# First loads in another order, first keys by pieces of 250 columns, low splits on VectorE, and six matmuls on ones ahead

### What is the reference?

```python
Q = (hidden_states @ Wq.T + bq).reshape(B, L, NH, HD)
K = (vision_features @ Wk.T + bk).reshape(B, Vn, NH, HD)
Vv = (vision_features @ Wv.T + bv).reshape(B, Vn, NH, HD)
scores = jnp.einsum('blhd,bvhd->bhlv', Q, K) / np.sqrt(HD).astype(np.float32)
mask = (attention_mask != 0)[:, None, None, :]
scores = jnp.where(mask, scores, -jnp.inf)
attn = jax.nn.softmax(scores, axis=-1)
ctx = jnp.einsum('bhlv,bvhd->blhd', attn, Vv).reshape(B, L, H)
attn_out = ctx @ Wo.T + bo
x = hidden_states + attn_out
mu = jnp.mean(x, axis=-1, keepdims=True)
var = jnp.mean(jnp.square(x - mu), axis=-1, keepdims=True)
return (x - mu) / jnp.sqrt(var + 1e-05) * ln_g + ln_b
```

### What was edited?

The value weights of the first half are loaded third, ahead of context pieces 2 to 5. The first keys are projected for 250 context rows as each piece comes, two pieces into one bank; the first two pieces are followed by the values of the first 500 rows, then come keys 2 to 5. All low parts of the first entry are made on VectorE. Six matmuls on a tile of ones come first, their result is overwritten. The mask is staged in another place, and two waits of ScalarE stand later.

```diff
             sp.wait_ge(wk_loaded[0], 16)
-            load_piece(0, 2)
-            load_piece(0, 3)
+            sp.dma_start(wv_raw[:, 0], wvT[:, 0]).then_inc(wv_loaded[0], 16)
             sp.dma_start(const_sb[:, :], constants).then_inc(consts_loaded, 16)
-            sp.dma_start(wv_raw[:, 0], wvT[:, 0]).then_inc(wv_loaded[0], 16)
-            load_piece(0, 4)
-            load_piece(0, 5)
-            sp.dma_start(mask_i, maskT).then_inc(mask_loaded, 16)
+            for i in range(2, NP):
+                load_piece(0, i)
+            sp.dma_start(mask_i, maskT.rearrange("b (c n) -> b c n", c=6)).then_inc(mask_loaded, 16)
...
+            pe.wait_ge(warm_set, 1)
+            for _ in range(WARM):
+                nc.tensor.matmul(ps_rows[0:PW, 0, 0:HW], warm[:, 0:PW], warm, start=True, stop=True)
+
+            def project_first_k(i):
+
+                q, half = divmod(i, 2)
+                pe.wait_ge(c_hi_ready, i + 1)
                 pe.wait_ge(wk_lo_ready, 1)
-                if bank_taken(0, "k", q):
+                if half == 0 and bank_taken(0, "k", q):
                     pe.wait_ge(*bank_taken(0, "k", q))
-                bank = part_bank(0, "k", q)[:, 0:SQ]
-                keys = slice(q * SQ, (q + 1) * SQ)
+                bank = part_bank(0, "k", q)[:, half * SP_:(half + 1) * SP_]
+                keys = slice(i * SP_, (i + 1) * SP_)
                 for k in range(KT):
                     nc.tensor.matmul(bank, wk_hi[:, 0, k], c_hi[:, k, keys], start=(k == 0), stop=False)
                     nc.tensor.matmul(bank, wk_lo[:, 0, k], c_hi[:, k, keys], start=False, stop=False)
-                for i in (2 * q, 2 * q + 1):
-                    pe.wait_ge(*low_split(0, i))
+                pe.wait_ge(*low_split(0, i))
                 for k in range(KT):
                     mm = nc.tensor.matmul(bank, wk_hi[:, 0, k], c_lo[:, k, keys], start=False, stop=(k == KT - 1))
-                mm.then_inc(kproj_done, 1)
+                if half:
+                    mm.then_inc(kproj_done, 1)
+
+            def project_first_v():
+
+                pe.wait_ge(wv_hi_ready, 1)
+                bank = part_bank(0, "v", 0)
+                for c in range(2):
+                    keys, cols = slice(c * SC, (c + 1) * SC), slice(c * DH, (c + 1) * DH)
+                    for k in range(KT):
+                        nc.tensor.matmul(bank[0:SC, cols], c_hi[:, k, keys], wv_hi[:, 0, k],
+                                         start=(k == 0), stop=False, skip_group_check=True)
+                        nc.tensor.matmul(bank[0:SC, cols], c_lo[:, k, keys], wv_hi[:, 0, k],
+                                         start=False, stop=False, skip_group_check=True)
+                pe.wait_ge(wv_lo_ready, 1)
...
             project_first_k(0)
             project_first_k(1)
-            project_v(0, 0, 8)
-            project_first_k(2)
+            project_first_v()
             project_v(0, 8, 16)
+            for i in range(2, NP):
+                project_first_k(i)
             project_q()
             project_v(0, 16, 24)
...
+            nc.vector.memset(warm, 1.0).then_inc(warm_set, 1)
...
             split_lo(0)
             split_lo(1)
-            split_lo(3)
-            dve.wait_ge(consts_loaded, 16)
-            evict_k_lo(0, 0)
             dve.wait_ge(wv_hi_ready, 1)
             nc.vector.tensor_tensor(wv_lo[:, 0], wv_raw[:, 0], wv_hi[:, 0].bitcast(F32),
                                     ALU.subtract).then_inc(wv_lo_ready, 1)
-            evict_k_lo(0, 1)
-            split_lo(5)
+            dve.wait_ge(consts_loaded, 16)
+            evict_k_lo(0, 0)
+            for i in range(2, NP):
+                split_lo(i)
             dve.wait_ge(mask_loaded, 16)
             nc.vector.tensor_scalar(mask_bias, mask_i, 0, MASKED, ALU.is_equal, ALU.mult).then_inc(mask_ready, 1)
             nc.vector.tensor_copy(ident_r[:, :], ident[:, 0:PW]).then_inc(ident_ready, 1)
+            evict_k_lo(0, 1)
             evict_k_lo(0, 2)
...
-            split_lo(0, 2)
-            split_lo(0, 4)
             pool.wait_ge(consts_loaded, 16)
```

More of the change, by code:

```diff
@@ L40 @@
 EPS = 1e-5
+WARM = 6
 MASKED = -3.0e38
@@ L115, in build_program @@
         v_flat = v_sb[:, :, :].rearrange("p c n -> p (c n)")
-        mask_bias = v_flat[0:B, 3 * D:3 * D + S]
+        mask_bias = v_sb[0:B, 0:6, DH:DH + S // 6]
         mask_i = mask_bias.bitcast(I32)
@@ L119, in build_program @@
         q_raw = att
+        warm = p_sum[:, 0].rearrange("p j n -> p (j n)")
         q_flat = q_nat[:, :, :, :, :].rearrange("p s g b l -> p (s g b l)").bitcast(F32)
@@ L153, in build_program @@
         consts_set = sem("consts_set")
+        warm_set = sem("warm_set")
         ones_cleared = sem("ones_cleared")
@@ L206, in build_program @@
         LAST = T - 1
-        LO_V = (0, 1, 3, 5)
         def piece(b, i):
@@ L221, in low_split @@
             if b == 0:
[L222 to L225, removed]
+                return c_lo_ready_v, i + 1
+            return c_lo_ready, (b - 1) * NP + i + 1
         def parts(t):
             if t == 0:
-                return ("k", 0), ("k", 1), ("v", 0), ("k", 2), ("v", 1), ("v", 2)
+                return ("k", 0), ("v", 0), ("v", 1), ("k", 1), ("k", 2), ("v", 2)
             return ("k", 0), ("k", 1), ("k", 2), ("v", 0), ("v", 1), ("v", 2)
@@ L303, in _ @@
             sp.wait_ge(rows_set, 1)
-            sp.dma_start(kk[100:100 + B, 0].bitcast(F32), mask_bias).then_inc(mask_loaded, 16)
+            sp.dma_start(kk[100:100 + B, 0].bitcast(F32).rearrange("b (c n) -> b c n", c=6),
+                         mask_bias).then_inc(mask_loaded, 16)
             for j in range(NJ):
-                sp.dma_start(kk[KR:KR + 1, j].bitcast(F32), mask_bias[0:1]).then_inc(mask_row_loaded[j], 16)
+                sp.dma_start(kk[KR:KR + 1, j].bitcast(F32).rearrange("b (c n) -> b c n", c=6),
+                             mask_bias[0:1]).then_inc(mask_row_loaded[j], 16)
             sp.wait_ge(mask_loaded, 32)
@@ L383, in project_v @@
                     if step % 8 == 0:
-                        if t == 0 and n == 0:
-                            pe.wait_ge(wv_lo_ready, 1)
                         if t == 2 and n == 0:
@@ L506, in add_residual @@
                 nc.tensor.matmul(out_banks[1][0:TR, :], ident[0:TR, 0:TR], y[0:TR, 1], start=False, stop=False)
-            def project_first_k(q):
-                for i in (2 * q, 2 * q + 1):
-                    pe.wait_ge(c_hi_ready, i + 1)
+            pe.wait_ge(warm_set, 1)
[4 more added lines that the diff above has]
+                pe.wait_ge(c_hi_ready, i + 1)
                 pe.wait_ge(wk_lo_ready, 1)
-                if bank_taken(0, "k", q):
+                if half == 0 and bank_taken(0, "k", q):
                     pe.wait_ge(*bank_taken(0, "k", q))
-                bank = part_bank(0, "k", q)[:, 0:SQ]
-                keys = slice(q * SQ, (q + 1) * SQ)
+                bank = part_bank(0, "k", q)[:, half * SP_:(half + 1) * SP_]
+                keys = slice(i * SP_, (i + 1) * SP_)
                 for k in range(KT):
@@ L519, in project_first_k @@
                     nc.tensor.matmul(bank, wk_lo[:, 0, k], c_hi[:, k, keys], start=False, stop=False)
-                for i in (2 * q, 2 * q + 1):
-                    pe.wait_ge(*low_split(0, i))
+                pe.wait_ge(*low_split(0, i))
                 for k in range(KT):
                     mm = nc.tensor.matmul(bank, wk_hi[:, 0, k], c_lo[:, k, keys], start=False, stop=(k == KT - 1))
-                mm.then_inc(kproj_done, 1)
+                if half:
[11 more added lines that the diff above has]
+                pe.wait_ge(wv_lo_ready, 1)
+                for c in range(2):
+                    keys, cols = slice(c * SC, (c + 1) * SC), slice(c * DH, (c + 1) * DH)
+                    for k in range(KT):
+                        mm = nc.tensor.matmul(bank[0:SC, cols], c_hi[:, k, keys], wv_lo[:, 0, k],
+                                              start=False, stop=(k == KT - 1), skip_group_check=True)
+                mm.then_inc(vproj_done, 1)
             project_first_k(0)
             project_first_k(1)
-            project_v(0, 0, 8)
-            project_first_k(2)
+            project_first_v()
             project_v(0, 8, 16)
+            for i in range(2, NP):
+                project_first_k(i)
             project_q()
@@ L704, in evict_v @@
                     act.wait_ge(pv_done, t - 2)
-                if t == 0 and n == 1:
+                if t == 1 and n == 0:
+                    act.wait_ge(c_lo_ready_v, NP)
+                if t == 2 and n == 0:
                     act.wait_ge(mask_loaded, 32)
@@ L709, in evict_v @@
                         act.wait_ge(mask_row_loaded[j], 16)
-                if t == 1 and n == 0:
-                    act.wait_ge(c_lo_ready, 2)
-                    act.wait_ge(c_lo_ready_v, len(LO_V))
                 c = (g % 2) * 2 * NV + 2 * n
@@ L747, in _ @@
             split_hi(0, 1)
```

(16 more changed lines are left out.)

### What did one profiled run look like?

How to read it: one execution, slowest core, us unless ns; L and a number is a source line. 1 busy time by engine, 2 the same in 40 slices (tenths; PEclk the granted TensorE clock), 3 DMA queues, 4 the chain that set the end, 5 groups by cost and what they waited for, 6 DMA issues and landing times.

```text
span 477.9 us, 10892 instructions; the slowest of 8 cores (475.6 to 477.9 us)
## 1 busy us (share of the span) xinstructions
PE 461.4 (97%) x4606; PEld 417.9 (87%) x4606; DVE 354.0 (74%) x405; ACT 207.6 (43%) x396; POOL 81.3 (17%) x59
## 2 busy tenths in 40 slices
PE   1999999999999999999999999999999999999995
PEld 1898989989898998989899898989999898989973
DVE  2545797767876876787787678767877787777975
ACT  3544543465433344365534433355544334334433
POOL 5303000053200000033400000024500000020073
PEclk9999999999999999999999999999999999999999
DMA  7977534448265641549344551738525662543601
GB/s 206 300 194 193 114 83 98 104 84 215 50 141 120 163 99 42 115 92 227 73 101 99 172 125 29 146 75 191 136 63 119 190 146 50 106 90 73 145 1 40
DMA packets 20480, 57.47 MB, mean 120 GB/s; under 512 B 9352, under 2 KB 9480, under 8 KB 20176
## 3 DMA queue, kind: packets, MB, share of 16 engines
q1 hardware_dynamic: 20432, 56.78, 51.4%
HBM read 18.28 MB, written 0.46 MB: 39 GB/s over the span
## 4 chain that ended last, share of the span: by engine, by line
PE 94%; DVE 2%; DMA 2%; ACT 1%; issue 0%; SPq 0%; DVEq 0%; ACTq 0%
PE ps_keys L436 16%; PE ps_rows L414 10%; PE ps_o L457 8%; PE ps_v L394 6%; PE ps_k L370 6%; PE ps_v L396 6%; PE ps_v L395 6%; PE ps_k L371 6%; PE ps_k L372 6%; PE ps_k L394 3%; PE ps_k L395 3%; PE ps_k L396 3%; PE ps_v L370 3%; PE ps_v L372 3%; PE ps_v L371 3%; DMA raw_sb<-ctxT 2%
## 5 line engine op out<-in xcount | busy, mean ns | idle before, releaser
L907 DVE TENSOR_REDUCE p_sum_sb<-p_ring_sb 125x112 f32<-125x1344 f32 x60 | 154.9, 2582 | 58.1 <-ACT p_ring_sb L730 56.8
L895 DVE TENSOR_REDUCE ps_rows<-ps_rows 112x1 f32<-112x1500 f32 x64 | 110.3, 1724 | 11.6 <-PE ps_rows L414 11.6
L730 ACT ACTIVATE p_ring_sb<-ps_keys 125x448 f32<-125x448 f32 x191 | 97.2, 543 | 36.2 <-PE ps_keys L436 34.5
L436 PEld LDWEIGHTS ps_keys<-qt_sb,kk_sb 99*125 99x125 f32 x764 | 97.6, 188 | 6.7 <-issue 1.2
L436 PE MATMUL ps_keys<-qt_sb,kk_sb 99*125 99x112 f32 x764 | 100.4, 267 | 0.1
L394 PE MATMUL ps_v<-wv_hi_sb,c_hi_sb 128*125 128x256 f32 x248 | 70.7, 285 | 0.0
L396 PE MATMUL ps_v<-wv_hi_sb,c_lo_sb 128*125 128x256 f32 x248 | 69.8, 281 | 0.0
L395 PE MATMUL ps_v<-wv_lo_sb,c_hi_sb 128*125 128x256 f32 x248 | 69.6, 281 | 0.0
L1080 POOL TENSOR_TENSOR qt_sb<-q_sb,const_sb 96x448 fp32r<-96x448 f32 x16 | 14.9, 930 | 293.2 <-PE ps_keys L436 276.8
L414 PE MATMUL ps_rows<-kk_sb,qt_sb 97*112 97x500 f32 x192 | 56.8, 404 | 0.0
L1068 POOL TENSOR_TENSOR c_lo_sb<-raw_sb,c_hi_sb 128x1000 fp32r<-128x1000 f32 x19 | 40.9, 2152 | 59.6 <-ACT c_hi_sb L689 59.6
(11 more groups left out here) (111 smaller groups left out, 659.1 us busy)
## 6 DMA issues: line engine op xcount, KB each, us to landing
kk_sb<-k_hi_sb SPq DMA_DIRECT2D x128, 187.5 KB, 3.3
kk_sb<-k_lo_sb SPq DMA_DIRECT2D x64, 187.5 KB, 3.1
raw_sb<-ctxT SPq DMA_DIRECT2D x21, 500.0 KB, 6.7
v_sb_sb<-ctxT SPq DMA_DIRECT2D x3, 500.0 KB, 10.4
p_ring_sb<-wvT SPq DMA_DIRECT2D x2, 512.0 KB, 13.5
p_ring_sb<-wqT SPq DMA_DIRECT2D x1, 1024.0 KB, 14.4
wo_out_sb<-woT SPq DMA_DIRECT2D x1, 1024.0 KB, 7.1
q_sb<-q_nat_sb SPq DMA_DIRECT2D x36, 28.0 KB, 1.9
```

The lines of the kernel that those rows point to most:

```text
L436: mm = nc.tensor.matmul(key_bank(n)[0:SC, c * PW:(c + 1) * PW], kk[0:KR + 3, j, at:at + SC], q, start=True, stop=True)
L730: nc.scalar.activation(p_ring[0:SC, u % NPR, i * SH:(i + 1) * SH], key_bank(n)[0:SC, 0:SH * PW].rearrange("p (c n) -> p c n", c=SH), ACT.E ...
L895: nc.vector.tensor_reduce(m, ps_rows[0:PW, :, 0:SQ], AX.XY, ALU.max).then_inc(raw_max_ready, 1)
L907: nc.vector.tensor_reduce(p_sum[0:SC, t % 2, j], p_ring[0:SC, u % NPR].rearrange("p c n -> p n c"), AX.X, ALU.add).then_inc(sum_ready, 1)
```

### What were the times without the change?

| | |
|---|---|
| median of 3 executions | 480.62 us (480.25 to 482.54) |
| the profiled execution | 479.97 us, span 477.9 us on its slowest core |
| spans of the cores | 475.6 to 477.9 us |
| TensorE matmul busy | 461.4 us (97%) |
| VectorE busy | 354.0 us (74%) |
| ScalarE busy | 207.6 us (43%) |
| GpSimd busy | 81.3 us (17%) |
| TensorE's share of the chain that ended last | 94% |

### What did the forecast say?

TensorE was taken to bound the kernel, without later slack. From 8.9 us, 14.2 us of work ends at 23.1, 4.2 us earlier; with full clock on some cores only and 0.5 us for value weights, gain near 2.6: 478.0 us, range 476.2 to 480.3.

### Faster or slower?

Slower: a run takes 0.88% more time than it did.

| | before | after |
|---|---|---|
| median time (10 executions each) | 481.28 us | 484.93 us (483.12 to 489.49) |
| ratio after / before | | 1.0088, 95% interval 1.0069 to 1.0108 |
| quotient of the two medians | | 1.0076 |
| profiled execution | 479.97 us, span 477.9 us | 485.9 us, span 484.1 us |
| mean span of the eight cores, profiled execution | 477.2 us | 481.1 us |

The change makes the kernel 0.9% slower (0.8% by the medians alone). Executions in which one die ran some per cent longer at a lower clock are left out of every time, ratio and mean in this document. The opening does get shorter, as forecast; what it gains is lost again, and more with it, around 40 us.

The account below looks back on a forecast made before the run.

Parts of the forecast that it names:

- The opening's gain: Opening, up to the query projection: earlier keys and a shorter value weights' wait, a gain near 2.6 us.
- The value weights' wait: TensorE's last gap in the opening, 0.55 us, for the value weights' low part; closing it was to give 0.5 us.
- a low clock was to cost some 3 us: Opening: if the clock stays low about as long as before, some 3 us are lost and the gain is 1.3 us.
- the forecast's own 5 against 2.7 us: Opening: the first twelve matmuls run at 1.2 GHz and cost about 5 us instead of 2.7.
- its sum of 14.2 us: Work before the query projection at full clock: 36 times 0.23 us for keys and 48 times 0.123 us for values.
- kept to the end since TensorE has no later slack. The later steps shift together with it.: After the opening: the gain near 2.6 us lasts to the kernel's end, with all later steps earlier too.
- The rival for a slower time: VectorE's six low splits, up to 1.81 us each, delay TensorE and score rows: 2 us lost, 482.6 us; chance 0.05.

### Why was the prediction wrong?

**The opening's gain came out as forecast, in part by luck.** The forecast was a gain of 2.6 us by an earlier start, a higher clock in the first keys and a shorter wait for the value weights. The query projection starts at 24.0 us on the mean of the cores, against 26.6 us before: 2.6 us, and 3.4 us on the slowest core. The parts were not as forecast. The six matmuls on ones were thought to end some 3 us before the first context piece comes, with full clock only on some cores; each stands as two records in the trace, on core 1 the six lasted until the first keys at 8.44 us, and the first keys ran at the full clock on all eight cores. On core 1 they even held the first keys up by about 0.9 us, from 7.58 us, when the piece was rounded, to 8.44. The value weights' wait hardly shrank on that core (0.55 to 0.50 us) and was 1.2 to 1.3 us on two others. And the clock was worth less than thought: a low clock was to cost some 3 us (the forecast's own 5 against 2.7 us make 2.3) and leave a gain of 1.3 us, but without the ones, with the first keys at the lower clock on all cores, the query projection started at 24.4 us, a gain of 2.2. With the ones ahead the first keys started later (8.5 against 7.9 us on the mean) and TensorE then waited for the second context piece and the value weights, so that the first values started only 0.5 us earlier: the loads set most of the opening. The forecast also counts six key and value groups before the query projection; there are five, three of keys and two of values, and its sum of 14.2 us rightly has five.

**The step that failed is "kept to the end since TensorE has no later slack. The later steps shift together with it."** They don't. The keys of stage 0, the first of the 16 stages, are copied into the tile that the scores read by twelve transfers. These come behind the copy of the mask, which waits for the last load of the context, and their issue ran from 27.1 to 37.4 us before and from 27.3 to 37.1 us after on core 1. The keys of stage 1 can't be evicted until the last has landed, at about 40.5 us. TensorE used to get there at the same moment; that its wait was short (0.7 us at most, and under 0.2 us on six of eight cores) did not show that there was room ahead of it. With its lead it waits 2.4 to 3.4 us on every core, and the lead is gone.

**The main cause of the slower time is what follows this wait.** In the pause TensorE's clock falls on seven of eight cores (granted clock 0.57 to 0.72 from 40 to 52 us, against 1.00 before), and the work behind it takes 4.3 us longer on core 1. Two runs show it. With stage 1's keys written elsewhere, so that nothing waits for the copies, the changed kernel took 480.0 us instead of 484.9, while the same edit in the kernel before (with ScalarE's wait for the second value weights moved as in the change) made no difference beyond the interval (480.15 us, ratio 0.9984 with an interval of 0.9964 to 1.0005). With the wait left in place but TensorE kept busy through it by three matmuls on ones, the granted clock behind it stayed at 1.00 on all eight cores and the kernel took 481.4 us: 0.24% above the kernel before and not 0.88%. So 3 to 3.5 us of the time, and 2.3 of the 3.1 us that the mean span had grown by, are what the low clock cost.

The Trainium skill, page "TensorE: Matmul & The Clock Gate", section "HAM oscillation — how this bites in real kernels", tells of the same pattern: a wait for a transfer between stretches of matmuls lets the clock drop, and the next stretch starts at half rate. The traces here agree, with 0.42 us for a matmul of 500 columns behind the pause and 0.23 us where TensorE was kept busy.

**The rival for a slower time was the wrong one.** It was that VectorE, with all six low splits and the mask, would hold TensorE and the score rows up. Each split took 1.20 us, the mask was done 1.3 us earlier than before on core 1, and TensorE's waits on core 1 name a low split only with 0.2 us. The score rows of stage 0 started 3.4 us earlier than before on core 1 (35.53 against 38.95 us). The new order with its splits but without the ones took 481.1 us, 0.26% over the kernel before, with the same mean span (477.4 against 477.3 us). The loss appears only with the ones, through pauses of 2.4 to 3.4 us and not 1.0 to 2.1; the ones' 0.4 us of lead are a part of that difference, a later landing of the copies (0.9 us on the mean) is the rest, and why they land later is open.

**What is left open.** With the clock kept up the kernel is still 0.24% above the one before. Some of that is a late key copy in later stages where the next entry's context is loaded: the time from one stage's fourth row maximum to the next stage's is then 28.0 to 29.2 us instead of 27.7, and in three profiled executions, of kernels with stage 1's keys elsewhere or with matmuls in the pause, once 31.1 to 31.6 us, with the clock falling again. No such interval is above 27.8 us in the profile of the kernel before; they are common in every kernel with the new order and the ones, and some cores have one with the new order alone or the ones alone. Why the copies land later there was not tried; that the cores no longer run at the same distance from each other is only a guess.

### What carries over to other kernels?

A lead is worth only the distance to the next thing that does not move with it. Before counting on an earlier start, follow each wait behind it to its source: one that ends in a transfer queue, and is short only because both sides arrive together, will swallow the lead. On TensorE the wait costs twice, since the clock may fall in it: keep the engine busy there, or better, take the buffer away from what it waits for, and look at every core's clock, as the time is that of the slowest.

### What did the runs show of the hardware?

- A pause of 2.4 to 3.4 us in a TensorE that had been busy for 30 us dropped its clock to half on seven cores of eight. Without the ones ahead pauses of 1.8, 2.0 and 2.1 us did so on three cores, while another of 1.8 us and four of 1.0 to 1.4 us did not; one of 1.7 us in a late stage did. Two cores with the same pause of 2.4 us differed (clock 0.72 and 1.00). On core 1 matmuls were back at 0.12 us only after 9.5 us of work (42.03 to 51.58 us), so a short pause can cost more in the work behind it than in itself.
- A float32 matmul shows as two records in the trace: six of 448 columns are twelve records and 4.72 us at the full clock, 0.39 us each; three are 2.46 us. So 448 columns of float32 took 0.79 us where 500 columns of the rounded format (fp32r in the lines) took 0.23 us.
- Copies of 187.5 KB into the tile that the scores read landed 3.3 us after their issue in the median, but one took 9.41 us. The median hides what one core of eight may get.
